# The last sequence's tail moved into the first pass of the second phase, and ScalarE's weight rounding there moved later

### What does this kernel compute?

```python
h = _layernorm(x) * (1 + ca) + sa
x = x + ga * mixer(h)                  # mixer: xz = h @ W_in.T ; scan over 512 tokens, 16 states
                                       #   y = (scan + x_ssm * D) * silu(z) ; out = y @ W_out.T
h = _layernorm(x) * (1 + cb) + sb      # input of the stack
for l in range(2):                     # the stack; b, n = 16 sequences of 512
    q, k, v = split(shift_token(h) @ wqkv[l])
    q, k = rotary_xpos(l2norm(q) * qs, l2norm(k) * ksc)
    h = h + local_attention(q, k, v) @ wo[l]          # windows of 128, keys of 2 windows, 8 heads
    u = _layernorm(shift_token(h)) * lg + lb
    a, g = split(u @ w1[l] + b1[l]); h = h + (a * gelu(g)) @ w2[l] + b2[l]
out = x + gb * h
```

### What does the change do?

The tail of sequence 15 is no longer done in phase one. Its steps are handed over and run inside phase two's first pass, at the places that `FIRST_ORDER` gives them. For that, the tiles it needs get fixed addresses that phase two does not use until then, banks 6 and 7 are left to it until its last step is done (two banks swap names in phase two), and the weight loads whose targets overlap the tail's tiles wait for its stores. ScalarE's rounding of `w1` moves from the value copy of window 0 to that of window 1, the rounding of `w2` and three parts from window 1 to window 2, and the last part (second layer's `w2` and five spare parts) from the value copy of window 3 to behind the first exponentials.

```diff
 def one_pass(i, parity, leads):
     for name, lead, *at in MIXER_SCHEDULE:
-        if lead in leads and name in steps:
+        if lead in leads and name in steps and not (name in TAIL_STEPS and i + lead == BATCH - 1):
             steps[name](i + lead, (parity + lead) % 2, *at)
...
+first.banks_free = (h2_done.sem, h2_done.at(BATCH))
...
-            def store_x1(s, slot, _):
-                if isinstance(s, int) and s == BATCH - 1:
-                    ... (the four waits) ; wait(sp, h2_stored, 0, 1) ; first.load(sp)
+            pipeline(sp, ...)
+            ... (the four waits) ; wait(sp, h2_stored, 0, 1) ; first.load(sp)
+            first.tail["SP"] = {"x1store": store_x1, "h2store": store_h2}
+            first.tail["PE"] = {"out": project_out, "mean2": mean_tail, "var2": var_tail}
+            first.tail["ACT"] = {"sq2": square_tail, "dev2": deviation_tail, "h2": modulate_tail}
+            first.tail["DVE"] = {"res": residual, "cen2": centre_tail, "xn2": normalise_tail}
...
 FIRST_ORDER = """
-pq:0 psq:0 pk:0 pss:0 pnorm:0 prate:0 vc:0 prot:0 v:0 psq:1 prate:1 padd:0 pss:1 pnorm:1 vc:1 pk:1 prot:1 v:1 pq:1
-hxload:0 padd:1 psq:2 pss:2 ptr:0 ptc:0 pnorm:2 vc:2 pq:2 pk:2 v:2 prot:2 ptr:1 prate:2 psq:3 padd:2 pq:3 pss:3
-ptc:1 prate:3 hxs:0 pnorm:3 ptc:2 vc:3 prot:3 v:3 padd:3 pk:3 ptc:3 pn:0.0 ptr:2 pn:0.1
+out:0 pq:0 pk:0 res:0 psq:0 pss:0 prate:0 pnorm:0 out:1 v:0 res:1 x1store:0 vc:0 prot:0 mean2:0 pk:1 pq:1 psq:1
+padd:0 cen2:0 sq2:0 pss:1 prate:1 var2:0 pnorm:1 v:1 dev2:0 vc:1 prot:1 padd:1 xn2:0 h2:0 h2store:0 hxload:0 ptr:0
+pq:2 pk:2 psq:2 pss:2 ptc:0 v:2 prate:2 pnorm:2 vc:2 prot:2 ptr:1 padd:2 pk:3 pq:3 psq:3 pss:3 ptc:1 prate:3 hxs:0
+pnorm:3 ptr:2 ptc:2 v:3 prot:3 padd:3 ptc:3 vc:3 pn:0.0 pn:0.1
...
 def load_first():
     ... (w1, w2, then)
     sp.wait_ge(qkv_cut, len(qkv_loaded))
+    for n in early:
+        load_spare(n)
+def load_rest():
     for stored, count in first.stored:
         sp.wait_ge(stored, count)
-    for n in range(len(spare) - 1):
+    for n in late[:-1]:
         load_spare(n)
...
 def values(s, slot, layer, t):              # ScalarE
     ...
-    if (s, t) == (0, 0):
+    if (s, t) == (0, 1):
         ... (round w_1)
-    if (s, t) == (0, 1):
+    if (s, t) == (0, 2):
         ... (round w_2) ; cut_spare(0, 3)
-    if (s, t) == (0, 3):
-        act.wait_ge(w_2_loaded, 16 * 6)
-        nc.scalar.activation(w_2_upper.bitcast(F32R), w_2_whole[:], ACT.Copy).then_inc(upper_done, 1)
-        cut_spare(3, len(spare))
 def exponentials(s, slot, layer, w):
     ...
+    if (s, w) == (0, 0):
+        act.wait_ge(w_2_loaded, 16 * 6)
+        nc.scalar.activation(w_2_upper.bitcast(F32R), w_2_whole[:], ACT.Copy).then_inc(upper_done, 1)
+        cut_spare(3, len(spare))
```

More of the change, by code:

```diff
@@ L8 @@
 from contextlib import ExitStack
+import math
 import numpy as np
@@ L43 @@
 FIRST_WEIGHTS_AT, FIRST_ROWS_AT = 27520, 43904
+LAST_U_AT, TAIL_AT = 137088, 194432
 LOWER_TAIL_AT = 64
@@ L69, with __init__ @@
 class Banks:
-    def __init__(self, tiles, uses, first, count, since):
+    def __init__(self, tiles, uses, first, count, since, busy):
         self.tiles, self.uses, self.first, self.count, self.since = tiles, uses, first, count, since
+        self.busy = busy
         self.at = {use[0]: n for n, use in enumerate(uses)}
@@ L97, in wait_free @@
                 break
+        else:
+            if bank in self.busy:
+                eng.wait_ge(*self.busy[bank])
     def wait_full(self, eng, s, name):
@@ L144 @@
     -1: "out res x1store mean2 cen2 sq2 var2 dev2 xn2 h2 h2store"}
+TAIL_STEPS = MIXER_STEPS[-1].split()
 MIXER_LEAD = {step: lead for lead, steps in MIXER_STEPS.items() for step in steps.split()}
@@ L248, in mixer_pass @@
                      y_sum[0][:], y_sum[1][:], work[:, 0, :], work[:, 1, :]]
-        ident = sb("ident", [P, P])
-        mean_mat = sb("mean_mat", [P, P])
         pick = sb("pick", [P, STATES])
-        picks = sb("picks", [P, STATES, P], BF16)
         skip_mat = sb("skip_mat", [P, INNER_CHUNKS, P])
@@ L259, in mixer_pass @@
         w_bc_in = [sb(f"w_bc_in{i}", [P, CHUNKS, 2 * STATES]) for i in range(2)]
-        w_out_t = sb("w_out_t", [P, INNER_CHUNKS, DIM])
+        h_upper, h_lower = (sb(f"h_part{i}", [P, CHUNKS, SEQ]) for i in range(2))
+        picks = sb("picks", [P, STATES, P], BF16)
         neg_a = sb("neg_a", [P, INNER_CHUNKS, STATES])
@@ L263, in mixer_pass @@
         skip_d = sb("skip_d", [P, INNER_CHUNKS])
-        ln_eps = sb("ln_eps", [P, 1])
         half_cut = sb("half_cut", [P, 2, 1])
@@ L270, in mixer_pass, with tail_sb, keep_until @@
         token_shift = sb("token_shift", [P, TILES])
+        bc = sb("bc", [2 * STATES, SEQ])
+        bc_mid = sb("bc_mid", [2 * STATES, SEQ], BF16)
+        bc_parts = [sb(f"bc_parts{i}", [P, SEQ], BF16) for i in range(2)]
+        at_tail = TAIL_AT
+        def tail_sb(name, shape):
+            nonlocal at_tail
+            at_tail += 4 * math.prod(shape[1:])
+            return nc.alloc_sbuf_tensor_at("a_" + name, shape, F32, offset=at_tail - 4 * math.prod(shape[1:]), align_bytes=4)
+        def keep_until(at):
+            assert nc.sbuf_base <= at
+            if nc.sbuf_base < at:
+                sb(f"kept{at}", [P, (at - nc.sbuf_base) // 4])
+        w_out_t = tail_sb("w_out_t", [P, INNER_CHUNKS, DIM])
+        last_x_t = tail_sb("x_t1", [P, CHUNKS, SEQ])
+        ident = tail_sb("ident", [P, P])
+        mean_mat = tail_sb("mean_mat", [P, P])
+        ln_eps = tail_sb("ln_eps", [P, 1])
+        last_u = nc.alloc_sbuf_tensor_at("a_u1", [P, INNER_CHUNKS, SEQ], F32, offset=LAST_U_AT)
         units = list(range(UNITS))
@@ L390, in mixer_pass @@
                       half_cut, skip_mat, signals, sems_cleared, (neg_mean, token_rate), load_first_x, first_statistics)
-        x_t = [sb(f"x_t{i}", [P, CHUNKS, SEQ]) for i in range(2)]
-        h_upper, h_lower = (sb(f"h_part{i}", [P, CHUNKS, SEQ]) for i in range(2))
+        x_t = [sb("x_t0", [P, CHUNKS, SEQ]), last_x_t]
         xs = [sb(f"xs{i}", [P, INNER_CHUNKS, SEQ]) for i in range(2)]
@@ L397, in mixer_pass @@
         dt = [sb(f"dt{i}", [P, INNER_CHUNKS, SEQ]) for i in range(2)]
[L398 to L401, removed]
+        u = [sb("u0", [P, INNER_CHUNKS, SEQ]), last_u]
+        c_wide = [sb("c_wide0", [P, GROUP, SEQ])]
+        keep_until(LAST_U_AT + 4 * INNER_CHUNKS * SEQ)
+        c_wide += [sb(f"c_wide{i}", [P, GROUP, SEQ]) for i in range(1, C_SLOTS)]
+        b_wide = [sb(f"b_wide{i}", [P, GROUP, SEQ]) for i in range(B_SLOTS)]
         decay = [sb(f"decay{i}", [P, GROUP, SEQ]) for i in range(DECAY_SLOTS)]
-        state = [sb(f"state{i}", [P, GROUP, SEQ]) for i in range(STATE_SLOTS)]
-        c_wide = [sb(f"c_wide{i}", [P, GROUP, SEQ]) for i in range(C_SLOTS)]
-        b_wide = [sb(f"b_wide{i}", [P, GROUP, SEQ]) for i in range(B_SLOTS)]
+        state = [sb(f"state{i}", [P, GROUP, SEQ]) for i in range(3)]
+        assert nc.sbuf_base == TAIL_AT
+        keep_until(-(-at_tail // 32) * 32)
+        state += [sb(f"state{i}", [P, GROUP, SEQ]) for i in range(3, STATE_SLOTS)]
         yv = u
@@ L497, in _ @@
                           "h2store": store_h2})
+            for signal, per_pass in ((xs_full, INNER_CHUNKS), (z_full, INNER_CHUNKS), (bc_full, 1), (dt_full, INNER_CHUNKS)):
+                wait(sp, signal, BATCH - 1, per_pass)
+            wait(sp, h2_stored, 0, 1)
+            first.load(sp)
+            first.tail["SP"] = {"x1store": store_x1, "h2store": store_h2}
         @block.tensor
@@ L852 @@
 BANK_OF = """
[L853 to L857, removed]
+q_t3:4 k_t3:3 v3:0 s0_0_0:4 s0_0_1:3 s0_1_0:7 s0_1_1:2 s1_0_0:0 s1_0_1:1 s1_1_0:6 s1_1_1:5 wo0:3 k0:1 q0:4 wo1:0 v0:2
+v1:5 pt0_0:7 pt0_1:0 mean:0 s2_0_0:5 s2_0_1:3 pt1_0:3 pt1_1:1 pt1_2:6 pt1_3:7 q1:0 k1:4 v2:3 var:2 o0:6 s2_1_0:6
+s2_1_1:7 q_t0:2 k_t0:5 q2:0 o1:6 s3_0_0:2 s3_0_1:4 g0:7 a0:2 g1:3 a1:5 k2:1 s3_1_0:3 s3_1_1:5 g2:4 a2:7 q_t1:4 k_t1:5
+g3:2 a3:5 pt2_0:7 g4:1 a4:6 pt2_1:7 wd0:4 wd1:0 pt2_2:3 g5:5 pt2_3:7 k3:1 pt3_0:6 q3:6 pt3_1:7 pt3_2:3 pt3_3:2 q_t2:5
+k_t2:3 o2:6 o3:5 y0:1 y1:7
 """
@@ L869 @@
 FIRST_ORDER = """
-pq:0 psq:0 pk:0 pss:0 pnorm:0 prate:0 vc:0 prot:0 v:0 psq:1 prate:1 padd:0 pss:1 pnorm:1 vc:1 pk:1 prot:1 v:1 pq:1
-hxload:0 padd:1 psq:2 pss:2 ptr:0 ptc:0 pnorm:2 vc:2 pq:2 pk:2 v:2 prot:2 ptr:1 prate:2 psq:3 padd:2 pq:3 pss:3
-ptc:1 prate:3 hxs:0 pnorm:3 ptc:2 vc:3 prot:3 v:3 padd:3 pk:3 ptc:3 pn:0.0 ptr:2 pn:0.1
-"""
-FIRST_STEPS = [at for at in steps_of(FIRST_ORDER) if at in LEADING]
-FIRST_PASS = [LEADING[at] for at in FIRST_STEPS] + [step for at, step in LEADING.items() if at not in FIRST_STEPS]
+out:0 pq:0 pk:0 res:0 psq:0 pss:0 prate:0 pnorm:0 out:1 v:0 res:1 x1store:0 vc:0 prot:0 mean2:0 pk:1 pq:1 psq:1
+padd:0 cen2:0 sq2:0 pss:1 prate:1 var2:0 pnorm:1 v:1 dev2:0 vc:1 prot:1 padd:1 xn2:0 h2:0 h2store:0 hxload:0 ptr:0
+pq:2 pk:2 psq:2 pss:2 ptc:0 v:2 prate:2 pnorm:2 vc:2 prot:2 ptr:1 padd:2 pk:3 pq:3 psq:3 pss:3 ptc:1 prate:3 hxs:0
```

(34 more changed lines are left out.)

### What did one profiled run look like?

The page is one execution under the profiler, slowest core; times in us unless marked ns, Lnnn a source line. Parts: engine busy times, 40 slices in busy tenths (PEclk is TensorE's granted clock), DMA queues, the critical chain, the costliest instruction groups (busy, mean ns, idle before and its releaser), DMA issues.

```text
span 4135.6 us, 61076 instructions
## 1 busy us (share of the span) xinstructions
PE 3954.6 (96%) x19870; PEld 2681.6 (65%) x19870; DVE 3612.4 (87%) x6114; ACT 2746.1 (66%) x5896; POOL 2694.6 (65%) x1298
## 2 busy tenths in 40 slices
PE   7999999999999999769999999999999999999997
PEld 4444444444444444247888888888888888888885
DVE  4999999999999999778878888888888788888884
ACT  6677777777777776345666667676766666676764
POOL 3999999999999999754444535444444445353442
PEclk8999999999999999879999999999999999999998
DMA  3333333333333333241000000001020100001010
GB/s 105 118 123 123 123 123 123 123 123 123 123 123 123 123 123 117 93 139 42 16 32 16 27 21 21 27 20 63 21 79 22 42 22 32 32 25 38 21 37 26
DMA packets 119610, 295.11 MB, mean 71 GB/s; under 512 B 21288, under 2 KB 45664, under 8 KB 119296
## 3 DMA queue, kind: packets, MB, share of 16 engines
q1 hardware_dynamic: 117424, 291.15, 21.2%
q10 hardware_dynamic: 1872, 0.05, 0.0%
HBM read 248.52 MB, written 42.64 MB: 70 GB/s over the span
## 4 chain that ended last, share of the span: by engine, by line
PE 28%; DVE 16%; ACT 7%; issue 5%; POOL 1%; DVEq 0%; SPq 0%; DMA 0%; ACTq 0%; POOLq 0%
PE b_bank L1497 6%; PE b_bank L1348 6%; PE b_bank L1441 4%; PE b_bank L1427 3%; PE b_bank L1411 3%; ACT b_scores L1576 2%; PE b_bank L1400 2%; DVE b_scores L1810 2%; DVE b_qk_rot L1775 2%; PE b_bank L1476 2%; DVE b_qk L1759 2%; PE b_bank L1380 1%; DVE b_probs_t L1823 1%; DVE b_hn_part L1868 1%; ACT b_h_part L1649 1%
## 5 line engine op out<-in xcount | busy, mean ns | idle before, releaser
L824 POOL TENSOR_TENSOR a_state<-a_state,a_c_wide 128x1024 f32<-128x1024 f32 x512 | 1194.4, 2366 | 19.7 <-DVE a_state L766 19.7
L1706 POOL TENSOR_TENSOR b_scores<-b_scores,b_row_rate 128x1024 f32<-128x1024 f32 (+1 forms) x256 | 488.2, 1918 | 821.3 <-DVE b_row_rate L1827 821.3
L584 PE MATMUL a_y_sum<-a_state,a_ident 128*128 128x512 f32 x2048 | 951.4, 597 | 6.8 <-POOL a_state L824 6.8
L766 DVE TENSOR_TENSOR_SCAN a_state<-a_decay,a_slot 128x1024 f32<-128x1024 f32 x352 | 789.8, 2275 | 0.7
L584 PEld LDWEIGHTS a_y_sum<-a_state,a_ident 128*128 128x128 f32 x2048 | 387.3, 191 | 383.2 <-issue 316.7
L1348 PE MATMUL b_bank<-b_w_qkv,b_hx_part 128*128 128x512 f32 x2304 | 616.0, 408 | 18.6 <-DVE b_w_qkv L1922 8.5
L1679 POOL TENSOR_TENSOR b_by_cos<-b_qk,b_rotary 128x1024 f32<-128x1024 f32 x128 | 336.4, 2628 | 322.7 <-DVE b_qk L1759 320.6
L1576 ACT ACTIVATE b_scores<-b_scores,b_row_bias 128x256 f32<-128x256 f32 (+1 forms) x1024 | 480.4, 472 | 91.7 <-DVE b_row_bias L1816 91.6
L695 ACT ACTIVATE a_decay<-a_dt,a_neg_a 128x512 f32<-128x512 f32 x704 | 455.1, 712 | 114.3 <-DVE a_state L766 113.9
L1476 PE MATMUL b_bank<-b_hn_part,b_w 128*128 128x512 f32 x2112 | 512.6, 395 | 6.3 <-DVE b_hn_part L1730 6.2
L1348 PEld LDWEIGHTS b_bank<-b_w_qkv,b_hx_part 128*128 128x128 f32 x2304 | 422.9, 191 | 114.1 <-DVE b_probs_t L1823 9.9
(11 more groups left out here) (211 smaller groups left out, 6898.4 us busy)
## 6 DMA issues: line engine op xcount, KB each, us to landing
a_c_wide<-bc_rows SPq DMA_DIRECT2D x256, 512.0 KB, 3.8
a_b_wide<-bc_rows SPq DMA_DIRECT2D x80, 512.0 KB, 4.7
b_hx<-stack_rows SPq DMA_DIRECT2D x64, 256.0 KB, 3.9
b_x_res<-stack_rows SPq DMA_DIRECT2D x32, 512.0 KB, 3.3
a_xt<-in_L_attn_x SPq DMA_DIRECT2D x16, 512.0 KB, 5.4
x_rows<-a_x_t SPq DMA_DIRECT2D x16, 512.0 KB, 5.3
stack_rows<-a_h_t SPq DMA_DIRECT2D x16, 512.0 KB, 5.2
stack_rows<-b_xc SPq DMA_DIRECT2D x16, 512.0 KB, 2.9
```

The costliest lines, as they stand in the source:

```text
L584: last = nc.tensor.matmul(y_sum[dd][:], ident[:], state[state_ring.slot[q]][:, i, :], start=False, stop=(j == GROUPS - 1 and i == GROUP - 1))
L766: nc.vector.tensor_tensor_scan(flat(h), flat(factor), flat(term), 0.0, ALU.mult, ALU.add).then_inc(scan_done.sem, 1)
L824: nc.gpsimd.tensor_tensor(h[:], h[:], c_wide[c_ring.slot[q // 2]][:], ALU.mult).then_inc(cmul_done.sem, 1)
L1706: nc.gpsimd.tensor_tensor(probs, probs, row_rate[:, w, at].unsqueeze(2).to_broadcast([P, 4, hi - lo]), ALU.mult)\
```

### How long did it take before?

| what | value |
|---|---|
| time, median of 3 runs | 4133.51 us |
| profiled execution: time / span | 4137.37 us / 4135.6 us |
| busy share of the span: TensorE / VectorE / ScalarE / GpSimd | 96% / 87% / 66% / 65% |
| busy in 1760 to 1780 us: TensorE / VectorE / ScalarE / GpSimd | 13.83 / 14.66 / 9.67 / 9.38 us |
| busy in 1780 to 1800 us: TensorE / VectorE / ScalarE / GpSimd | 11.00 / 18.86 / 6.81 / 14.20 us |
| last tail on VectorE: two residual adds, centring, scaling | 0.75 each, 1.22, 1.22 us |
| last tail on TensorE: projection, mean, variance | 7.13, 1.98, 1.98 us |
| last tail on ScalarE: squares, logarithm, exponential, modulation | 1.06, 0.66, 0.58, 1.52 us |

### Faster or slower?

The kernel needs nearly the same time, 0.35% less.

The changed kernel takes 4120.61 us (median of five runs, 4116.1 to 4122.63), the kernel before 4133.67 us beside it: 13.06 us less, a ratio of 0.9965 with a 95% interval of 0.9954 to 0.9977. The profiled execution of the changed kernel took 4116.1 us, the quickest of its five, and that of before 4137.37 us, more than any of the five timed runs beside it. The two traces are therefore 21.3 us apart (spans 4135.6 and 4114.3 us), 8 us more than the medians.

The account below looks back on a forecast made before the run. Only one serial chain was taken to run between last gate and phase two; moving it into the first pass, itself a chain through VectorE, gives 18.5 - 6 - 2.6 = about 10 us: 4123.5 us, 8 in 10 between 4116 and 4130 us.

Parts of the forecast that it names:

- the 6 us of the forecast: End of window 3's rotation in phase two's first pass: about 6 us late against its own start, 12.5 us early in all.
- The start of phase two comes 18.5 us earlier: Between last gate and phase two: the serial chain leaves, 0.8 us stays for the barrier, about 18.5 us gained.
- The first half of the projection fits where TensorE waits for the weight cut: Head of phase two: the tail's first projection half, 3.5 us, fits into TensorE's wait for the weight cut.
- The second residual add, the second half, the mean, the scaling and the modulation delay window 1 by 3.8 us and window 2 by about 8 us: First pass: residual add delays window 0 by 0.75 us; window 1's queries and keys 3.8 us later, about 8 by window 2.
- Some 2 us come back where GpSimd held up VectorE: First pass: GpSimd's first long subtraction no longer holds up VectorE's small operation, some 2 us back.
- The first masks keep their distance of 12.1 us from that rotation, whatever ScalarE rounds: After window 3's rotation: masks wait for GpSimd's three spare parts and stores, 12.1 us; removing ScalarE's 4.85 us rounding gains nothing.
- Behind the first exponentials the rounding costs 2.6 us: Behind the first exponentials: the moved rounding makes the next sequence's squares, at 1823.80 us before, about 2.6 us later.
- The forecast of a slower kernel: First pass: late queries stall tail steps 14 us, late weight loads 8 more: 4137 us; slower by over 0.2%, chance 0.05.

### Why was the prediction right, and where steps of it missed?

The main cause of the gain is that a serial chain (the last sequence's projection, residual and layer norm), which had the core to itself for 19.0 us between the two phases, now runs beside the first pass of phase two and costs there 5.0 us. The experiment that shows it: with the tail put back into phase one and all else of the change kept, the kernel took 4132.76 us beside 4133.8 us before the change; with the tail moved, 4120.61 us. That was forecast, with 4123.5 us and a range of 4116 to 4130 us, and the direction, the main mechanism and the range held. That the 5.0 us came near the 6 us of the forecast is in part luck: the first projection half cost more than forecast, and more came back elsewhere. The first pass of phase two works through four windows of 128 tokens, 0 to 3; times below are counted from the start of phase two where nothing else is said. The terms, one by one:

- **The start of phase two comes 18.5 us earlier.** It came 19.0 us earlier (0.31 us after the last gate, the end of the scan, in place of 19.32). The barrier was put at 0.8 us and measured 0.3 us.
- **The first half of the projection fits where TensorE waits for the weight cut.** This step failed. The weight cut is the splitting of the first weights, for which TensorE waited 3.56 us at the head of phase two. But TensorE first had to pass its semaphore increments there, 3.4 us that used to pass unseen in the same wait. The half, 3.67 us at full clock, started behind them, and after 4.4 us without a product TensorE had a granted clock of 0.69 over the next 5.5 us (in part 1.2 and not 2.4 GHz), so it took 5.37 us. The first queries came 4.6 us later than before. With this half put ahead of the increments, it ran at a granted clock of 1.00, the first queries were back at 3.61 us (3.56 before the change), and the kernel took 4117.22 us.
  Putting work ahead of the queries also gave something back, which the prediction did not have. Before the change TensorE came to them after 8.47 us without a product, with a granted clock of 0.50 at their start, and their 18 products took 6.85 us; in the changed kernel the first 12 took 3.37 us. So of the 4.6 us by which the queries began late, only 2.5 us were left at the sum of window 0's squares (12.20 against 9.73 us). With the half ahead of the increments that sum came at 7.43 us, earlier than before the change. The Trainium skill, in "TensorE: Matmul & The Clock Gate", section "What's actually happening", says that the throttled state is the default and activity releases it; the trace agrees with its 0.69 after the gap of 4.4 us and 1.00 after one of 1.2 us.
- **The second residual add, the second half, the mean, the scaling and the modulation delay window 1 by 3.8 us and window 2 by about 8 us.** The sum of window 1's squares started 3.8 us later (22.19 against 18.41 us after the start) and that of window 2's 6.8 us later (34.20 against 27.38). The first number came right by luck: 2.5 us of it were already there at window 0, from the step above, where 0.75 us was forecast.
- **Some 2 us come back where GpSimd held up VectorE.** More came back. VectorE's small operation took 0.17 us and not 1.94 us in window 2, and 0.57 us and not 2.03 us in window 3. In between 1.5 us were lost again, as window 3's queries and keys came late from TensorE (granted clock 0.56 from 1766.9 to 1773.4 us). Window 3's rotation ended 5.0 us late against a forecast of 6.
- **What the whole tail costs in the first pass.** With its work left out, the pass is 4.2 us shorter and the kernel takes 4117.77 us. With only the first half moved ahead of the increments, the pass is 3.9 us shorter. So the place of that one half decides nearly the whole net price of the merged tail. The rest of the tail is not free: with the half moved, the sum of squares came 1.75 us earlier in window 0 than without the tail's work, and 2.1 us later in window 2. What TensorE's higher clock gains there and what the rest costs cancel by the end of the pass.
- **The first masks keep their distance of 12.1 us from that rotation, whatever ScalarE rounds.** Right, with 12.4 us. The masks are written to the tile of the last part that is stored, and in both traces the first mask starts 1.6 us after SyncE has issued the last of these stores. With the rounding at its old places, the last copy of turned queries came 5.6 us later against the rotation and nothing followed from it; the kernel took 4119.32 us, the same as with the rounding moved.
- **Behind the first exponentials the rounding costs 2.6 us.** Mis-sized: it cost about 0.5 us (by the seven traces between 0.3 and 0.9). I took the first of the two squares of the next sequence, which ScalarE began at 1823.80 us before. VectorE's sum of squares waited for the second, at 1826.23 us, and that one waited for TensorE. The rounding filled this wait.
- **A term that was not forecast.** In the two profiled runs, 2.1 us more came from VectorE's sine products of sequence 1, 4.58 us in place of 6.64 us. It is no merit of the tail's move: with the tail back in phase one the pair also took 4.58 us, and with the tail's work left out 6.67 us. Whether it is chance from run to run or fixed by the kernel is not shown (see the last section).

The sum in the traces is thus 19.0 - 5.0 - 0.3 - 0.5 + 2.1 = 15.2 us (from unrounded terms), where 18.5 - 6 - 2.6 = 10 was forecast. The medians say 13.06 us, between the two. Without the 2.1 us the traces give 13.1 us, but how often these fall to either kernel in a timed run is not seen, so the agreement may be chance.

The forecast of a slower kernel (stalls in turn, 4137 us) did not come near, but the order of the merged steps matters: with all tail steps at the head of the first pass the kernel took 4130.75 us, and only 3 of the 13 us were left. TensorE's first queries then stood behind the whole tail, 20.6 us into the phase.

### What carries over to other kernels?

A serial end of one phase can be hidden in the first pass of the next, if its tiles and banks are kept apart; count what it costs by the engine that carries the new pass, window by window. Work moved ahead of a stretch that began after a wait can speed that stretch up, when the wait had lowered TensorE's granted clock: read the clock on both sides of the wait. Look at what the instruction streams do at the head of a block, semaphore increments among them: they are not counted as busy and pass unseen only as long as the engine would wait anyway, and the first real work belongs ahead of them. Moving work off an engine that waits later for something else gains nothing; ask which of the waits at the meeting point ends last.

### What did the runs show of the hardware that was not expected?

- TensorE's third of the semaphore increments, about 20, cost 3.4 us between the barrier and its first product (3.39 us of "issue" in the chain of waits of the changed kernel). When eight products stood first, the first of them started 0.2 us after the barrier, and the increments passed while they ran.
- VectorE and GpSimd, starting at most 0.02 us apart on operands that both read from SBUF, end in one of two ways. In the profiles of before and of the kernel without the tail's work, VectorE's pair of products took 6.64 and 6.67 us beside a GpSimd subtraction of 3.49 us; in the other five, 4.55 to 4.58 us beside 4.00 to 4.02 us. In the first case both products wait: before the change they took 4.05 and 2.66 us, and each ended 0.55 us after the GpSimd instruction beside it. In the second, the first is through in 0.68 us, GpSimd's instruction is longer by 0.5 us, and the second product takes 3.98 us and ends 0.54 us after it. The two outcomes differ by 2.1 us in the profiled time. The Trainium skill, in "SBUF — State Buffer", section "SBUF: two separate sides", says that a VectorE instruction with two inputs in SBUF and a GpSimd instruction that reads SBUF need a shared port pair, which the one that starts first holds for the whole instruction while the other blocks. The trace agrees as far as one waits for the end of the other, in both directions; which of them was first it does not show, as VectorE's recorded start is never the later one.
- The first 170 us of phase one differ by up to 5.7 us between runs of nearly the same program: with a granted clock of 0.64 in 25 to 50 us (before) the second load of rows was issued at 166.00 us, with 0.86 (changed) at 160.40 us. The two kernels with the whole tail in phase one had both the lowest clock there (0.64) and the latest load (166.00 and 165.85 us); the other five had 0.71 to 0.86 and 160.26 to 163.67 us. No experiment was made on what sets it; seven profiles do not tell whether any part of it belongs to the kernel.
